# Nystrom attention inside a vision tower: clearings behind their first use, row sums inverted inside the matrix inverse, products with V by column halves

## The edit

The clearing of `max1` moves behind the small constants and TensorE no longer waits for them at its start; the first four banks of long scores come ahead of kernel2's scores; kernel2 is normalized by GpSimd instead of VectorE; the turned maxima of kernel3 are added up over the two halves by the product itself; the products with V use the left and right 64 columns of the array for the two heads of a pair and form only the 17 needed columns, all in one bank; ScalarE copies the row sums of kernel1 to SBUF, and VectorE inverts them there in 16 pieces of 128 columns in the six rounds of the inverse. Some groups change places.

```diff
-        groups = k2 + k3 + [k1[0]] + n3 + [k1[1]] + kt + [k3t[0]] + [k1[2]] + n1[0] + [k3t[1]] + [[("sums",)]] + n1[1]
-        groups += [k3t[2]] + [[("inv",)]] + n1[2] + k1t[0] + k1t[1] + [[("W", n)] for n in range(3)] + k1t[2]
+        groups = k3[:2] + k2 + k3[2:] + [k1[0]] + n3 + [k3t[0]] + kt + [k1[1]] + n1[0] + [k3t[1]] + [[("sums",)]] + [k1[2]]
+        groups += n1[1] + [k3t[2]] + [[("inv",)]] + n1[2] + k1t[0] + k1t[1] + k1t[2] + [[("W",)]]
         groups += [[("su", hh, g)] for g in range(2) for hh in range(2)]
-        by_scalar = ("k2", "kt", "k3T", "k1T")
+        by_scalar = ("k2", "kt", "k3T", "k1T", "su")
...
                 nc.gpsimd.memset(max3[:, :, :, :, :], 0.0).then_inc(s["max_zero"], 1)
-                nc.gpsimd.memset(max1[:, :, :, :, :], 0.0).then_inc(s["max_zero"], 1)
...
                 pool.wait_ge(s["ones_ready"], 5)
+                nc.gpsimd.memset(max1[:, :, :, :, :], 0.0).then_inc(s["max_zero"], 1)
+                pool.wait_ge(s["k2_sums"], 1)
+                nc.gpsimd.tensor_tensor(K[:, :, :], kexp[:, :, :], kinv[:, :].unsqueeze(2).to_broadcast([P, COMBOS, LM]),
+                                        ALU.mult).then_inc(s["k2_ready"], 1)
...
             def _(pe):
-                pe.wait_ge(s["ones_ready"], 5)
...
                     elif kind == "n3":
                         hg = group[0][1]
+                        pe.wait_ge(s["ones_ready"], 5)
                         pe.wait_ge(s["k3max_placed"], 4)
                         for b in range(B):
-                            last[0] = pe.transpose(bank[0][:, b * P:(b + 1) * P], max3[:, b, hg, :, :].rearrange("p r x -> p (r x)"),
-                                                   c.ident[:, :])
+                            last[0] = pe.matmul(bank[0][:, b * LM:(b + 1) * LM], max3[:, b, hg, :, :].rearrange("p r x -> p (r x)"),
+                                                ident_one[:, 0:LM], start=True, stop=True)
...
                     elif kind == "W":
                         pe.wait_ge(*jobs.taken(("k3T", HG - 1, 3)))
-                        for i in range(8):
-                            b, p = divmod(8 * group[0][1] + i, PAIRS)
+                        for co in range(COMBOS):
+                            b, p = divmod(co, PAIRS)
                             for j in range(TPB):
                                 tile = TPB * b + j
-                                last[0] = pe.matmul(bank[0][:, i * 2 * SLOT:(i + 1) * 2 * SLOT],
-                                                    k3T[:, tile, 2 * p:2 * p + 2, :].rearrange("p h l -> p (h l)"),
-                                                    c.Vslots[:, tile, 2 * p:2 * p + 2, :].rearrange("p h x -> p (h x)"),
-                                                    start=(j == 0), stop=(j == TPB - 1))
+                                for half in range(2):
+                                    h = 2 * p + half
+                                    last[0] = pe.matmul(bank[0][64 * half:64 * half + 64, co * (HD + 1):(co + 1) * (HD + 1)],
+                                                        k3T[:, tile, h, :], c.Vslots[:, tile, h, 0:HD + 1],
+                                                        start=(j == 0), stop=(j == TPB - 1), tile_position=(0, 64 * half))
...
+                    elif kind == "su":
+                        _, hh, g = key
+                        act.wait_ge(*jobs.ready(key))
+                        last = nc.scalar.copy(c.k1inv[:, hh, g * BANK:(g + 1) * BANK], bank[0:HF, :])
...
+                dve.wait_ge(*jobs.taken(k2[-1][-1]))
+                nc.vector.reciprocal(kinv[:, :], ksum[:, :]).then_inc(s["k2_sums"], 1)
+                dve.wait_ge(s["max_zero"], 2)
                 first_max(0)
                 for hg in range(HG):
                     dve.wait_ge(*jobs.ready(("n3", hg)))
-                    q = c.QL[:, hg, :].rearrange("p (b l) -> p b l", b=B)
-                    src = jobs.bank(("n3", hg)).rearrange("p (b h l) -> p b h l", b=B, h=2)
-                    step.then(nc.vector.tensor_tensor(q, q, src[:, :, 0, :], ALU.add))
-                    nc.vector.tensor_tensor(q, q, src[:, :, 1, :], ALU.add).then_inc(s["vector_took"], 1)
-                dve.wait_ge(*jobs.taken(k2[-1][-1]))
-                step.then(nc.vector.reciprocal(kinv[:, :], ksum[:, :]))
-                nc.vector.tensor_tensor(K[:, :, :], kexp[:, :, :], kinv[:, :].unsqueeze(2).to_broadcast([P, COMBOS, LM]),
-                                        ALU.mult).then_inc(s["k2_ready"], 1)
-                first_max(1)
+                    q = c.QL[:, hg, :]
+                    nc.vector.tensor_tensor(q, q, jobs.bank(("n3", hg))[:, 0:B * LM], ALU.add).then_inc(s["vector_took"], 1)
...
-                for g in range(2):
-                    for hh in range(2):
-                        dve.wait_ge(*jobs.ready(("su", hh, g)))
-                        nc.vector.reciprocal(c.k1inv[:, hh, g * BANK:(g + 1) * BANK], jobs.bank(("su", hh, g))[0:HF, :]
-                                             ).then_inc(s["vector_took"], 1)
...
+                pieces = [(hh, slice(at, at + P)) for hh in range(2) for at in range(0, T, P)]
+                def invert_sums(n):
+                    for hh, z in pieces[n:n + 1]:
+                        nc.vector.reciprocal(c.k1inv[:, hh, z], c.k1inv[:, hh, z])
                 for it in range(ITERS):
...
                         minus(R[:, z, :], A[:, z, :], 0).then_inc(s["rest_ready"], 1)
-                    for name in ("C", "E"):
+                    invert_sums(3 * it)
+                    for n, name in enumerate(("C", "E")):
                         for g in range(G):
...
+                        invert_sums(3 * it + 1 + n)
```

More of the change, by code:

```diff
@@ L1313, in nystrom_kernels @@
         k1t = [[[("k1T", 2 * hg + x, g) for x in range(2)] for g in range(2)] for hg in range(HG)]
-        groups = k2 + k3 + [k1[0]] + n3 + [k1[1]] + kt + [k3t[0]] + [k1[2]] + n1[0] + [k3t[1]] + [[("sums",)]] + n1[1]
-        groups += [k3t[2]] + [[("inv",)]] + n1[2] + k1t[0] + k1t[1] + [[("W", n)] for n in range(3)] + k1t[2]
+        groups = k3[:2] + k2 + k3[2:] + [k1[0]] + n3 + [k3t[0]] + kt + [k1[1]] + n1[0] + [k3t[1]] + [[("sums",)]] + [k1[2]]
+        groups += n1[1] + [k3t[2]] + [[("inv",)]] + n1[2] + k1t[0] + k1t[1] + k1t[2] + [[("W",)]]
         groups += [[("su", hh, g)] for g in range(2) for hh in range(2)]
-        by_scalar = ("k2", "kt", "k3T", "k1T")
+        by_scalar = ("k2", "kt", "k3T", "k1T", "su")
         order = [(key, "s" if key[0] in by_scalar else "v") for group in groups for key in group]
-        names = JOB_SEMS + "kmax_ready max_zero ones_zero ones_ready k3max_placed k2_ready colsum_took spread_ready dinv_ready"
+        names = JOB_SEMS + "kmax_ready max_zero ones_zero ones_ready k3max_placed k2_sums k2_ready colsum_took spread_ready dinv_ready"
         with stage(nc, names) as (block, s):
@@ L1460, in _, with score_max @@
                 grouped = lambda m: m.rearrange("p (b g r) -> p b g r", b=B, g=HG)
[L1461 to L1464, removed]
+                def score_max(key):
+                    kind, rp, n = key
+                    dve.wait_ge(*jobs.ready(key))
+                    if kind == "k2":
                         src = jobs.bank(key)[:, 0:6 * LM].rearrange("p (b g l) -> p b g l", b=2, g=HG)
@@ L1467, in _ @@
                                                 ).then_inc(s["kmax_ready"], 1)
[L1468 to L1471, removed]
+                    else:
                         nc.vector.tensor_reduce(k3max.rearrange("p (f r) -> p f r", r=2)[:, 2 * n:2 * n + 2, rp],
@@ L1474, in _ @@
                                                 ).then_inc(s["vector_took"], 1)
+                for group in k3[:2] + k2 + k3[2:]:
+                    for key in group:
+                        score_max(key)
                 dve.wait_ge(*jobs.taken(k3[-1][-1]))
-                dve.wait_ge(s["max_zero"], 2)
+                dve.wait_ge(s["max_zero"], 1)
                 for half in range(2):
@@ L1512, in _ @@
                         "p (c x) -> p c x", c=KTB)[:, :, LM]).then_inc(s["colsum_took"], 1)
-                first_max(2)
+                first_max(1)
                 add_max(0)
@@ L1521, in _ @@
                     [COMBOS, 2, LM])).then_inc(s["spread_ready"], 1)
+                first_max(2)
                 add_max(1)
@@ L1527, in _ @@
                 add_max(2)
[L1528 to L1537, removed]
-                for g in range(2):
-                    for hh in range(2):
-                        dve.wait_ge(*jobs.ready(("su", hh, g)))
-                        nc.vector.reciprocal(c.k1inv[:, hh, g * BANK:(g + 1) * BANK], jobs.bank(("su", hh, g))[0:HF, :]
-                                             ).then_inc(s["vector_took"], 1)
+                dve.wait_ge(*jobs.ready(("W",)))
+                src = jobs.bank(("W",))[:, 0:COMBOS * (HD + 1)].rearrange("p (c x) -> p c x", c=COMBOS)
```

(3 more changed lines are left out.)

## The computation

```
Q, K, V = x @ w_qkv                      # per head 256 x 16, Q scaled by 1/4
Q_lm, K_lm = means of 4 neighbouring tokens   # 64 x 16
kernel1 = softmax(Q @ K_lm.T)            # 256 x 64
kernel2 = softmax(Q_lm @ K_lm.T)         # 64 x 64
kernel3 = softmax(Q_lm @ K.T)            # 64 x 256, the "long scores"
def iterative_inv(K, n_iter=6):
    V = K.T / max(sum(K, axis=-2))
    for _ in range(n_iter):
        KV = K @ V
        V = 0.25 * V @ (13 I - KV @ (15 I - KV @ (7 I - KV)))
    return V
SV  = kernel1 @ iterative_inv(kernel2) @ (kernel3 @ V)
out = SV @ w_proj + b_proj + V
```

## The kernel as it stood

| what | value |
|---|---|
| time, median of 3 runs (range) | 1294.96 us (1292.82 to 1295.68) |
| profiled execution: time, span | 1292.31 us, 1290.6 us |
| TensorE, VectorE, ScalarE, GpSimd busy in the span | 79%, 41%, 29%, 19% |
| second block of the stage (scores) | from 383.7 to 460.3 us of the span |
| third block (inverse) | from 460.5 to 528.8 us |
| granted clock 390 to 400, 410 to 420, 450 to 460, 460 to 470, 470 to 520 us | 0.83, 0.66, 0.74, 0.75, 1.00 |
| VectorE busy in 450 to 460 us, TensorE busy there | 10.00 us, 0.00 us |

### Its profile

The page is one execution under the profiler, slowest core; times in us unless marked ns, Lnnn a source line. Parts: engine busy times, 40 slices in busy tenths (PEclk is TensorE's granted clock), DMA queues, the critical chain, the costliest instruction groups (busy, mean ns, idle before and its releaser), DMA issues. The chain is left out here.

```text
span 1290.6 us, 21476 instructions
## 1 busy us (share of the span) xinstructions
PE 1019.9 (79%) x8507; PEld 802.6 (62%) x8507; DVE 526.8 (41%) x1281; ACT 371.1 (29%) x850; POOL 246.4 (19%) x268
## 2 busy tenths in 40 slices
PE   7888897798987979855998489439994898509994
PEld 7466485454746779744998264339992555408994
DVE  0483764454236475541222562512225254621222
ACT  0434534233332313212443211202221244403220
POOL 0100694331010000222322000022221000041221
PEclk9888988798997989956999699659996999658997
DMA  9500000000020000086643594054433800026443
GB/s 370 147 1 1 0 1 1 3 1 1 1 71 2 2 3 4 3 168 203 217 151 99 130 206 77 0 169 145 144 125 87 162 1 1 1 65 214 151 151 107
DMA packets 53410, 109.23 MB, mean 85 GB/s; under 512 B 6232, under 2 KB 34768, under 8 KB 53184
## 3 DMA queue, kind: packets, MB, share of 16 engines
q1 hardware_dynamic: 37232, 83.65, 23.5%
q0 software_dynamic: 5856, 13.20, 3.0%
q10 hardware_dynamic: 10224, 11.01, 2.7%
HBM read 89.51 MB, written 18.34 MB: 84 GB/s over the span
## 5 line engine op out<-in xcount | busy, mean ns | idle before, releaser
L2042 PE MATMUL psum<-moe_w,moe_hidden 128*128 128x192 f32 x552 | 99.4, 331 | 0.0
L251 PE MATMUL psum<-ident,normed 128*96 128x128 f32 (+1 forms) x168 | 35.5, 344 | 75.1 <-DVE normed L242 61.6
L2042 PEld LDWEIGHTS psum<-moe_w,moe_hidden 128*128 128x128 f32 x552 | 88.6, 190 | 2.9
L1990 POOL DMA_INDIRECT returned_rows<-moe_rows,moe_goes_to x46 | 48.8, 1062 | 183.3 <-DVE moe_rows L2118 183.3
L2118 DVE TENSOR_SCALAR moe_rows<-psum 128x192 f32<-128x192 f32 x46 | 16.5, 358 | 158.9 <-PE psum L2042 158.9
L251 PEld LDWEIGHTS psum<-ident,normed 128*96 128x96 f32 (+1 forms) x168 | 21.5, 157 | 87.4 <-DVE normed L242 46.0
L2027 PE MATMUL psum<-moe_rowsT,moe_w 128*128 128x128 f32 x552 | 71.6, 281 | 0.0
L2027 PEld LDWEIGHTS psum<-moe_rowsT,moe_w 128*128 128x128 f32 x552 | 69.7, 197 | 0.6 <-ACT moe_rowsT L2070 0.3
L2103 DVE COPY moe_w<-experts_w 128x1158 f32 (+1 forms) x46 | 35.0, 763 | 51.5 <-issue 29.2
L2089 ACT ACTIVATE moe_hidden<-psum,moe_w 128x128 f32<-128x128 f32 x138 | 38.2, 375 | 59.8 <-PE psum L2032 59.8
L2011 PE MATMUL psum<-ident,moe_rows 128*128 128x128 f32 x46 | 15.1, 327 | 49.0 <-DMA moe_rows<-block_rows 49.0
(11 more groups left out here) (486 smaller groups left out, 2282.4 us busy)
## 6 DMA issues: line engine op xcount, KB each, us to landing
moe_w<-moe_w_dram SPq DMA_DIRECT2D x46, 576.0 KB, 3.8
switch_w<-switch_w_dram SPq DMA_DIRECT2D x23, 576.0 KB, 3.9
block_rows<-zero_row SPq DMA_DIRECT2D x3, 2219.5 KB, 13.6
experts_w<-moe_w_dram SPq DMA_DIRECT2D x2, 2304.0 KB, 18.7
experts_w<-moe_w_dram SPq DMA_DIRECT2D x6, 768.0 KB, 22.8
experts_w<-switch_w_dram SPq DMA_DIRECT2D x1, 4608.0 KB, 35.1
experts_w<-switch_w_dram SPq DMA_DIRECT2D x3, 1536.0 KB, 38.0
patches<-patches_dram ACTq DMA_DIRECT2D x8, 512.0 KB, 11.9
```

The costliest lines, as they stand in the source:

```text
L251: last = pe.transpose(jobs.bank(key)[0:n, i * P:(i + 1) * P], self.XN[:, 2 * q + i, lo:lo + n], self.c.ident[:, :])
L1990: nc.gpsimd.indirect_dma_start(c.returns, at, xs[:, b, 1:1 + D], None).then_inc(soft["returned"], 16)
L2042: last = pe.matmul(c.bank[2 * u][:, 0:D], hid[b % 2][:, m, :], r2[b % RING2][:, m, :], start=(m == 0), stop=(m == FT - 1))
```

## Measured

The kernel now needs 0.61% less time.

The changed kernel takes 1286.56 us (median of 4 runs, 1285.56 to 1287.43) against 1294.65 us before (4 runs, 1292.82 to 1295.68): the ratio is 0.9939, with a 95% interval of 0.9922 to 0.9956. It is faster by 8.1 us, where 21 us were forecast, and its time lies outside the range of 1265 to 1282 us. The profiled execution of after took 1287.09 us, its span is 1285.3 us.

A forecast was written before the change was run, and what follows sets the result against it. The stage was taken as bound by a chain through TensorE and VectorE, nearly idle at both ends. Terms of -6.3, -4, -3, -9.8, -2 and +4 were summed to -21 us: 1274 us, range 1265 to 1282.

The forecast's parts named there:

- The start of the block: Score block's start: TensorE begins at once, 5.7 us, and long scores no longer behind the exponentials, about 0.6: -6.3 us.
- The end: Score block after the row sums: only a ScalarE copy follows instead of VectorE's inversion; 14.1 us become 4.3: -9.8 us.
- The products with V: Score block: 192 records with half the weight columns replace 96 in 10.93 us; taken as 8 us: -3 us.
- The inverse's first products: Start of the inverse: 5.02 us at a granted clock of 0.75 get shorter, coming sooner after work: -2 us.
- The 16 pieces in its rounds: Inverse: pieces of 128 columns stand ahead of subtractions TensorE needs soon, 0.7 us a round on the chain: +4 us.
- The middle: Middle of the score block: VectorE loses normalizing K2 (1.76 us), three additions of about 0.42 and one bank: -4 us.
- The strongest way to a slower kernel: 192 products +11 us, pieces 26 instead of 4, nothing won in the middle or from the clock: about 1317 us.

## Looking back

### Why the prediction was wrong

The kernel became 8.1 us faster, where 21 us were forecast, because the inversion of kernel1's row sums no longer stands alone at the end of the score block. With that part alone in the kernel before, the time was 1286.6 us, the same as with the whole change. The other parts won about 11 us at the block's start and in the products with V and lost most of it in the middle of the block (8.2 us), where TensorE ran at half clock: 34 us of the block stood at a granted clock of 0.50.

Term by term, from the two traces:

- The start of the block was forecast at 6.3 us less: TensorE need not wait for the constants, and long scores come first. The last maximum of the long scores ended at 404.59 us before and at 397.77 after; with entries to the block 0.76 us apart that is 6.1 us less. Right.
- The end was forecast at 9.8 us less, since after the sums only a copy follows. From the first sum to the inverse's first product it was 14.42 us before and is 4.58 after: 9.8 us less. Right.
- The products with V were forecast at 3 us less. They took 10.93 us before and take 5.78 after: 5.2 us less. The forecast put them at 8 us, between 5.5 with overlapping column halves and 11 without; the time measured is that of overlapping halves, so the term was right in kind and too small. The Trainium skill, "TensorE: Matmul & The Clock Gate", section "LDWEIGHTS (loading the stationary operand)", gives the time of a load in ns as its number of columns divided by 1.2. The trace agrees for 128 columns at full clock (96 loads in 10.79 us before, one every 112 ns, against an estimate of 107 ns by the page); with 64 columns in two halves 192 loads took 5.68 us, one every 30 ns, where that rule alone gives an estimate of 53 ns, as if two ran side by side. At half clock the rule is off by two: 24 loads of 128 columns in 5.19 us are one every 216 ns.
- The inverse's first products were forecast 2 us shorter, and they went from 5.02 to 3.01 us. The 16 pieces in its rounds were forecast at 4 us and cost 2.9. Right.
- The middle was forecast at 4 us less, because VectorE loses work there (normalizing kernel2 and three additions). From the end of that last maximum to the first products of k1T (kernel1's second scores) it was 25.20 us before (404.59 to 429.79) and is 33.36 after (397.77 to 431.13): 8.2 us more. **This is the step that failed**, by 12.2 us. The forecast counted there only what leaves VectorE's row and left TensorE's products at the durations of the trace before, most of them measured at a granted clock of 1.00. It counted the clock only as a gain, in the inverse's first products; that the clock could be lost in the middle had no term. After, VectorE was busy for 6.90 of the first 20.50 us there and TensorE for 18.52, so TensorE set the pace.

With k1T's products, 1.0 us longer because the clock came back only during them, and the application, 0.45 us longer, these terms make up the 10.6 us by which the stage is shorter in the traces.

What happened instead: TensorE, started earlier, waited 2.38 and 2.46 us for the exponentials of kernel2 (0.84 and 2.46 us before), and the clock fell to 0.50 at 392.5 us. Before, the clock fell too, at 400.2 us, but the work right behind the longer wait was the last three pairs of long scores, one behind the other (48 records of 256 columns in 4.29 us), and the clock was back at 403.6 us, as the short products began. The change leaves one pair there (16 records), then 64 records of kernel1's scores and the 24 records that turn and add the maxima of kernel3. TensorE was busy by the records through all of it, and yet the clock came back only at 413.0 us. That the three pairs brought it back earlier before is the likely reading; no run moved them alone. The maxima took 5.38 us instead of 1.53, and a group of 64 short products at half clock 3.69 instead of 2.0 us; at 420 us the clock fell once more, for 13.5 us.

Two runs show that the clock is the cause of this loss and not the order of the groups by itself. With 512-column products, whose results are overwritten, added into TensorE's waits the clock stayed at 1.00 to 433 us, and the stretch from the maxima to k1T went from 31.12 to 20.44 us with the same groups in the same order, 10.7 us less. That kernel took only 1283.2 us: the added products delayed the start of the stretch by 3.7 us, and the clock fell later, under the products with V. With only the transposes of the maxima put back, the clock came back 10 us earlier, and the kernel took 1276.6 us against 1293.3 us before on the same chip: 16.7 us less, inside the range that was forecast. The change itself, run again, showed the same two stretches at half clock.

So in the change as it stands the form of the maxima was the part that turned a gain of 17 us into one of 8. In the traces 7.3 us of this lie in the stage: its own records are 2.6 us longer, the clock that stays down behind them costs 7.3 us more up to k1T, and some of that comes back, because with the transposes the clock falls later, under the products with V. The rest lies behind the stage and is not explained. By itself this form is harmless: in the kernel before, where the clock is up at that place, it took 2.89 us and the kernel 1291.5 us, slightly less than before. And with the waits filled the transposes gained nothing over it (1283.6 against 1283.2 us).

What stays open: why the clock falls a second time. It does so in every trace of the changed block: at 420 us in the change (418.3 us when run again), at 415.4 us with filled waits and transposes together, at 430.4 us with the transposes alone put back and at 433.4 us with the filled waits alone. In the last two it fell in the midst of the products with V, which together with the sums then took 3.2 us longer. In the three traces with the old form of these products (the kernel before, the moved sums alone, the new maxima alone) the clock stayed at 1.00 from 417 us to the end of the sums; whether the new form brings it down was not tested. Also, the stage is 10.6 us shorter in the trace and the time only 8.1 us; the part of the span behind the stage, which no edit touches, took between 739.4 and 745.8 us in the eight traces (739.4 in that of before), so this difference is not placed.

The strongest way to a slower kernel, 192 products with V as dear as the 96 before and pieces at twice their share, did not occur: 5.78 us and 0.94 us a piece. It was put at about 1317 us; its terms add up to about 1316.

### What to carry to other kernels

Read the granted clock of the very stretch that is to move before pricing TensorE's records by their durations: here the same records took nearly twice as long (3.69 instead of 2.0 us) once the clock had fallen ahead of them. Price a new form by the clock at its place: 24 products instead of 12 transposes, which save VectorE three additions, cost nothing where the clock was up and 10 us of the stretch up to kernel1's second scores where it was down. And move a long operation that nobody waits for out of a block's end into an engine's waits elsewhere: that alone gave as much as the whole change here.

### What was not expected of the hardware

- A TensorE that is busy by its records for 18.5 of 20.5 us may stay at half clock all that time: these were short products of 64 columns behind weight loads of 128. Twelve transposes of 2.82 us in the place of 24 products of 5.38 us were followed by the full clock at 403.1 us instead of 413.0.
- The clock can also fall while TensorE is busy by its records without a gap: with the transposes put back it fell at 430.4 us, 3.5 us into products of 17 columns behind weight loads of 64, and with the waits filled at 433.4 us, 4.0 us into them. The same products, begun 4 us after the clock had come back, stood at 1.00 to their end in the change.
- A float32 product against a stacked identity, which adds two halves while it turns them, stands as two records where the transpose stands as one: 24 for 12, 2.79 against 1.5 us at full clock.
- A reciprocal of 96x512 from PSUM took 3.29 us and of 96x128 from SBUF 0.94 us: four pieces are 0.47 us dearer than the whole; size and place changed together, so which of them costs is not shown.
